# Attention beside a mixture of experts: strips in row pieces, mixes and setup moved, the last division on chip

## The chip, the cores and the metric

The kernel runs on one core of a Trainium2 chip as one launch. The metric is the time of an execution in microseconds (us) on the device; the runs are told by their median.

## The reference

```python
xn = layernorm(x)                       # x: [32, 256, 128], no scale
# attention, 16 heads of 8 channels, over sequences of 256
q = xn @ Wq + bq
k = (xn @ Wk + bk) @ Wl + bl
v = (xn @ Wv + bv) @ Wl + bl
attn = softmax(q @ k.T / sqrt(8)) @ v   # per head and sequence
# experts: 8 of them, the 2 best per token
logits = (xn @ gate_w + gate_b) / 0.9
p = softmax(logits where among the 2 best, else -inf)
e_i = gelu(xn @ w1[i] + b1[i]) @ w2[i] + b2[i]
moe = layernorm(sum_i p_i * e_i) * ln_g + ln_b
out = x + attn @ Wo + bo + moe
```

All numbers are float32. There are 8192 tokens.

## The kernel before

Each engine has a program of its own, written by hand in order, and semaphores join them. Tokens go in 16 **blocks** of 512 (two sequences). For each block b there is a **max half** and a **soft half**; TensorE's `max_half` is at L1340 and its `soft_half` at L1385, and VectorE (L1003, L1065), ScalarE (L669, L692) and SyncE (L381, L407) have functions of the same names.

*Attention.* The queries and keys of a block, each split into a high and a low part, lie in SBUF as the **strips** `Qs` and `Ks`, two buffers each: for each of four heads j of a plane 32 partitions, 24 rows of them data (rows 32j to 32j+23) and row 24 the row maximum m (in Qs) or a constant (in Ks). They are made by writing `q_hl` and `k_hl` to DRAM (`store_q`, `store_k`, L326, in a soft half two blocks ahead) and reading `q_dram` and `k_dram` back, 128 rows of 8 KB each (`load_qk`, L615, on ScalarE's queue at step i == 2 of a max half). The max half finds the row maxima of the scores in 16 units (`max_scores` L1251, `take_max` L931; six of them early, in the soft half before), turns them (`make_mT` L1243, two sides) and takes them through DRAM into row 24 of Qs (`store_m` L342, `load_m` L346). The soft half goes over 16 units n: scores with m subtracted (`soft_scores` L1278), exp (ScalarE, L667), product with the values and a column of ones (`weigh` L1291), copy to `o_sb` (`take_o` L952). The sums go to DRAM (`store_o` L352, one store per two of four planes, 128 rows), and back as denominators `den_c` and numerators `num` (`load_num` L357: four loads and one). VectorE takes the reciprocal (`recip` L958), which goes to DRAM and back spread out (`store_r`, `load_r` L368), GpSimd multiplies (`weigh_num` L533), TensorE projects (`attn_out` L1238) and VectorE adds the residual (`attn_add` L965): for block b this runs during block b+1.

*Experts.* The router runs in three groups of blocks; tokens are sent by indirect DMA from GpSimd to `xs_dram` in the order of their experts (`send` L501), in tiles of 256 rows with one expert each. A max half holds up to seven tiles, one per step i: `up` (L1324), `gelu` (ScalarE L660), `down` (L1334), `take_y` (VectorE L944); the first tile's `up` ends the soft half before. The weights of a tile lie in one of WB = 4 buffers. SyncE loads them in its fixed order:

```python
            def after_tile(q):                      # L310, shortened
                sp.wait_ge(y_done, q + 1)
                ...                                 # store y of tile q
                load_xg(q + XB)
                load_w(q + WB)                      # L291: w_buf (L296), rec_buf (L298)
```

*Finishing.* For a block c of finished tokens GpSimd gathers two expert results a token (`gather` L512, eight indirect DMAs), VectorE **mixes** them in three parts (`mix` L968), GpSimd takes the inverse deviation (`rstd2_of` L535), VectorE normalises (L996), GpSimd scales and adds in `finish_block` (L539, two operations), and SyncE stores (`store_out` L377). `COMBINE` says in which half which blocks are mixed; the order on GpSimd is in `work` (L560): finishes of the half before, sends, `weigh_num`, then rstd and gathers.

*Setup.* Block 0's strips are made first, then the router's logits for the first eight blocks (`first_logits` L1174, `turn_x` L1163) and block 0's values; SyncE's main loop and ScalarE's first `max_half` (which also writes the expert records `wrec`, `store_record` L623) follow.

## Time and profile before

| | us |
|---|---|
| three runs | 1058.63, 1059.05, 1068.97; median 1059.05 |
| profiled execution: time, span of its instructions | 1057.94, 1056.2 |
| mean granted TensorE clock in it | 0.884 |
| busy in the span: TensorE, VectorE, ScalarE, GpSimd | 849.2, 627.9, 484.7, 365.2 |
| mean busy share of the 16 DMA engines, slice by slice | 0.2 to 0.9, mostly 0.5 to 0.7 |

The span goes from the first instruction to the last. A stage is read from the first exp of a half to the first exp of the next: S is a soft half, M a max half. A clock of 1.00 in a row is the higher level of TensorE's clock (2.4 GHz), 0.50 the lower one (1.2 GHz).

### The profile page before, as it was taken

The numbers are of one execution on the slowest core, as the hardware profiler recorded it, in microseconds if no ns is written. First come the engines' busy times: TensorE is split into PE (matmuls) and PEld (weight loads), VectorE is DVE, ScalarE is ACT, GpSimd is POOL, SyncE is SP. The second block draws the span as 40 slices with busy tenths as digits, with TensorE's granted clock in tenths as the row PEclk, the third lists the DMA queues.
The fourth block names the chain that finished last, engine by engine and source line by source line (L and its number), as shares of the span: only waits on it lengthen the run. The fifth ranks groups of instructions, "written<-read, shape, count | busy, mean of one in ns | idle before, by whom it ended". The sixth has DMA issues, their size and how long they took to land.

```text
span 1056.2 us, 19383 instructions
## 1 busy us (share of the span) xinstructions
PE 849.2 (80%) x7129; PEld 607.7 (58%) x7129; DVE 627.9 (59%) x1246; ACT 484.7 (46%) x779; POOL 365.2 (35%) x369
## 2 busy tenths in 40 slices
PE   4758799788996879978898997979797978885770
PEld 4634585556855457665666766565674746643330
DVE  5585446566476534646565564646557856874771
ACT  3305466255563435536373653636464444432350
POOL 2471200055372303707062100106048176350472
PEclk9999799889998789989899998989897988956585
DMA  7496665746646456576567556467655765333231
GB/s 274 141 259 233 206 246 208 261 154 215 201 171 228 144 194 200 183 248 208 220 215 257 162 185 237 151 222 230 222 162 167 246 188 205 99 122 129 62 115 62
DMA packets 114437, 201.44 MB, mean 191 GB/s; under 512 B 20648, under 2 KB 61096, under 8 KB 110248
## 3 DMA queue, kind: packets, MB, share of 16 engines
q1 hardware_dynamic: 93336, 140.80, 39.4%
q10 hardware_dynamic: 12816, 42.62, 11.1%
q0 software_dynamic: 8192, 16.79, 5.7%
q8 instruction: 57, 0.93, 0.4%
q14 instruction: 36, 0.29, 0.1%
HBM read 124.00 MB, written 78.27 MB: 192 GB/s over the span
## 4 chain that ended last, share of the span: by engine, by line
PE 52%; DVE 22%; issue 14%; DMA 6%; POOL 4%; ACT 1%; SPq 1%; POOLq 0%; DVEq 0%; ACTq 0%
PE c_ps L1324 14%; PE ab_ps L1334 13%; DVE mx L934 8%; PE ab_ps L1291 8%; PE s_ps L1278 3%; PE s_ps L1258 2%; PE ab_ps L1142 2%; DVE o_sb L956 2%; DMA rden<-r_dram 2%; POOL xs_dram L509 1%; PE ab_ps L1301 1%; PE c_ps L1258 1%; PE ab_ps L1144 1%; PE ab_ps L1143 1%; POOL yg L521 1%
## 5 line engine op out<-in xcount | busy, mean ns | idle before, releaser
L667 ACT ACTIVATE prob<-s_ps 128x1024 f32<-128x1024 f32 x256 | 253.6, 1023 | 218.7 <-PE s_ps L1278 218.5
L934 DVE TENSOR_REDUCE mx<-s_ps 128x4 f32<-128x1024 f32 x146 | 171.2, 1215 | 107.9 <-PE s_ps L1258 107.9
L1324 PE MATMUL c_ps<-xgT,w_buf 128*128 128x256 f32 x680 | 186.8, 423 | 56.6 <-issue 46.2
L660 ACT ACTIVATE h<-c_ps,rec_buf 128x256 f32<-128x256 f32 x340 | 137.0, 471 | 204.5 <-PE c_ps L1324 204.4
L1334 PE MATMUL ab_ps<-rec_buf,h 128*128 128x128 f32 x1360 | 176.9, 286 | 11.6 <-DVE mT L942 9.9
L1324 PEld LDWEIGHTS c_ps<-xgT,w_buf 128*128 128x128 f32 x680 | 136.7, 212 | 81.7 <-issue 50.0
L1334 PEld LDWEIGHTS ab_ps<-rec_buf,h 128*128 128x128 f32 x1360 | 166.7, 200 | 17.3 <-issue 11.0
L1291 PE MATMUL ab_ps<-prob,V 128*16 128x256 f32 x2048 | 156.3, 429 | 8.5 <-DVE o_sb L956 5.7
L533 POOL TENSOR_TENSOR num<-num,rden 128x512 f32<-128x512 f32 x16 | 20.3, 1268 | 409.1 <-DMA rden<-r_dram 373.2
L934 DVE TENSOR_REDUCE mx<-c_ps 128x4 f32<-128x1024 f32 x110 | 134.2, 1220 | 13.8 <-PE c_ps L1258 13.3
L509 POOL DMA_INDIRECT xs_dram<-xn,dest x128 | 123.7, 966 | 49.1 <-issue 37.1
L521 POOL DMA_INDIRECT yg<-y_dram,dest x128 | 123.8, 967 | 40.1 <-issue 37.2
L1278 PE MATMUL s_ps<-Qs,Ks 25*128 25x256 f32 x1024 | 119.5, 352 | 16.0 <-DMA Qs<-m_dram 12.3
L1278 PEld LDWEIGHTS s_ps<-Qs,Ks 25*128 25x128 f32 x1024 | 77.0, 208 | 82.6 <-issue 41.0
L956 DVE COPY o_sb<-ab_ps 128x512 f32<-128x512 f32 x64 | 43.8, 685 | 85.8 <-PE ab_ps L1291 85.5
L1258 PE MATMUL c_ps<-Ks,Qs 24*128 24x256 f32 x440 | 64.2, 375 | 36.2 <-DVE mx L934 36.2
L1291 PEld LDWEIGHTS ab_ps<-prob,V 128*16 128x16 f32 x2048 | 49.8, 102 | 67.3 <-issue 22.7
L1258 PEld LDWEIGHTS c_ps<-Ks,Qs 24*128 24x128 f32 x440 | 39.1, 219 | 46.1 <-DVE mx L934 46.1
L948 DVE TENSOR_TENSOR ysb<-ab_ps,rec_buf 128x256 f32<-128x256 f32 x85 | 34.9, 411 | 50.5 <-PE ab_ps L1334 48.0
L1258 PE MATMUL s_ps<-Ks,Qs 24*128 24x256 f32 x584 | 46.7, 360 | 4.7 <-DVE mx L934 4.7
L527 POOL TENSOR_TENSOR xres<-xres,res_bias 128x512 f32<-128x512 f32 x16 | 20.4, 1273 | 84.6 <-DMA xres<-in_x 84.5
L1258 PEld LDWEIGHTS s_ps<-Ks,Qs 24*128 24x128 f32 x584 | 28.9, 207 | 33.9 <-issue 25.1
(157 smaller groups left out, 855.6 us busy)
## 6 DMA issues: line engine op xcount, KB each, us to landing
rec_buf<-wrec SPq DMA_DIRECT2D x85, 322.0 KB
w_buf<-in_w SPq DMA_DIRECT2D x85, 256.0 KB
o_dram<-o_sb SPq DMA_DIRECT2D x32, 512.0 KB
Qs<-q_dram ACTq DMA_DIRECT2D x15, 1024.0 KB, 5.9
Ks<-k_dram ACTq DMA_DIRECT2D x15, 1024.0 KB, 9.5
q_dram<-q_hl SPq DMA_DIRECT2D x48, 256.0 KB
k_dram<-k_hl SPq DMA_DIRECT2D x48, 256.0 KB
xg<-xs_dram SPq DMA_DIRECT2D x85, 128.0 KB, 3.8
```

The lines of the kernel that those rows point to most:

```text
L509: nc.gpsimd.indirect_dma_start(xs_dram[SLOTS[g]], bass.IndirectOffsetOnAxis(ap=dest[:, t, k:k + 1], axis=0), xn[:, t, :], None).then_inc(s ...
L521: nc.gpsimd.indirect_dma_start(yg[:, c % 2, t, k, :], None, y_dram[g], bass.IndirectOffsetOnAxis(ap=dest[:, c * T + t, k:k + 1], axis=0)). ...
L660: nc.scalar.activation(h[:, q % 2, c, :], c_ps[:, c // 2, c % 2 * TS:(c % 2 + 1) * TS], ACT.Gelu, bias=rec_buf[:, q % WB, B1 + c:B1 + c + ...
L667: nc.scalar.activation(prob[:, n % PSLOTS], s_ps[:, n % 2], ACT.Exp, scale=SCALE).then_inc(exp_done, 1)
L934: nc.vector.tensor_reduce(mx[:, 2 * s:2 * s + 2, 4 * g + j:4 * g + j + 2].rearrange("p u j -> p j u"), banks.rearrange("p j (u k) -> p j u ...
L948: nc.vector.tensor_tensor(ysb[:, q % YB, :, :], b_ps[:, 0:TS].rearrange("p (u d) -> p u d", u=2), rec_buf[:, q % WB, B2:REC].unsqueeze(1). ...
L956: nc.vector.tensor_copy(o_sb[:, g, :], a_ps).then_inc(o_out, 1)
L1258: last = nc.tensor.matmul(banks[:, d, u * SEQ:(u + 1) * SEQ], Qs[rows, b % 2, g, s * SEQ + u * P:s * SEQ + (u + 1) * P], Ks[rows, b % 2, g ...
L1278: last = nc.tensor.matmul(s_ps[:, n % 2, d, u * SEQ:(u + 1) * SEQ], Ks[rows, b % 2, g, s * SEQ + u * P:s * SEQ + (u + 1) * P], Qs[rows, b ...
L1291: last = nc.tensor.matmul(a_ps[rows, s * SEQ:(s + 1) * SEQ], V1[:, b % 2, 2 * s + u, 4 * j + g, :], prob[:, (2 * m + j // 2) % PSLOTS, j % ...
L1324: last = nc.tensor.matmul(c_ps[:, c // 2, c % 2 * TS:(c % 2 + 1) * TS], w1_buf[:, q % WB, c * P:(c + 1) * P], xgT[:, q % 2, :], start=True ...
L1334: last = nc.tensor.matmul(b_ps[:, u * P:(u + 1) * P], h[:, q % 2, c, u * P:(u + 1) * P], rec_buf[:, q % WB, W2 + c * P:W2 + (c + 1) * P], ...
```

## The change

1. **Strips.** `q_dram` and `k_dram` hold 24 rows per head and not 32. ScalarE loads the next block's strips as eight DMAs of 24 rows (192 KB each), a pair (Qs and Ks of one j) at each of steps 2 to 5; block 0's are loaded in the same pieces by SyncE. The constant row of Ks is written once, in the setup.
2. **Sums.** All four planes of `o_sb` are stored after the last `take_o`, in four DMAs of nine rows; the denominators come back in one load. The rows of `wo_sb` are permuted to fit, by four strided loads.
3. **Mixes.** Blocks 6 to 8 are mixed in max half 12 and 9 to 11 in max half 13 (before: 6 and 9 in soft halves 11 and 12), 12 in soft half 14, 13 to 15 in soft half 15. There are three gather buffers and not two; in `work` the rstds of a half's other blocks follow its first gather, and the further gathers come after them.
4. **Setup.** `make_k(0)` stands before the first logits; max half 0 is written out as `first_max_half`, with logits 4 to 7 between the max scores; side 0 of its maxes is stored and loaded ahead of side 1; the clearing of `xs_dram` and the stores of the records are moved on ScalarE.
5. **End.** The max scores of block 15 start at unit 3 of soft half 14; side 0 of the maxes of blocks 14 and 15 is turned at unit 11 (before: 14), stored and loaded ahead of the residual. The last block's sums are turned on TensorE, divided on VectorE and turned back, without DRAM.
6. The counts of tiles sent per half (`SEND`) change.

```diff
-WB, XB, YB = 4, 6, 4
+WB, XB, YB, YG = 4, 6, 4, 3
...
+RECIP_AT, STRIPS_AT = 3, 2
...
+LAST_EARLY = {3: (0, 1), 4: (3,), 5: (2,), 6: (5,), 7: (4,), 8: (7, 6), 9: (8,), 10: (9,), 11: (10,), 12: (11,), 13: (12, 13),
+              14: (15,), 15: (14,)}
...
-COMBINE = {("M", 6): (0,), ("M", 7): (1,), ("M", 8): (2,), ("M", 9): (3,),
-           ("M", 11): (4, 5), ("S", 11): (6,), ("M", 12): (7, 8), ("S", 12): (9,), ("M", 13): (10, 11),
-           ("S", 14): (12, 13), ("S", 15): (14, 15)}
-MIX_AT = {("S", 11): ((4, 7, 11),), ("S", 12): ((4, 7, 11),), ("S", 14): ((3, 5, 7), (9, 11, 13)), ("S", 15): ((0, 1, 2), (6, 8, 10))}
-SEND = {("S", 2): 8, ("M", 3): 8, ("S", 3): 8, ("M", 4): 8, ("S", 5): 6, ("S", 6): 5, ("S", 7): 5}
+COMBINE = {("M", 6): (0,), ("M", 7): (1,), ("M", 8): (2,), ("M", 9): (3,), ("M", 11): (4, 5), ("M", 12): (6, 7, 8),
+           ("M", 13): (9, 10, 11), ("S", 14): (12,), ("S", 15): (13, 14, 15)}
+MIX_STEPS = ((1, 2, 3), (3, 4, 5), (5, 6, 6))
+MIX_AT = {("S", 14): ((0, 1, 2),), ("S", 15): ((0, 1, 2), (4, 5, 6), (8, 9, 10))}
+NORM_AT = (7, 11, 14)
+SEND = {("S", 2): 9, ("M", 3): 9, ("S", 3): 9, ("M", 4): 5, ("S", 5): 6, ("S", 6): 5, ("S", 7): 5}
...
-        q_dram = dram("q_dram", [4, 32, PL, BLK])
-        k_dram = dram("k_dram", [4, 32, PL, BLK])
+        q_dram = dram("q_dram", [4, 24, PL, BLK])
+        k_dram = dram("k_dram", [4, 24, PL, BLK])
         m_dram = dram("m_dram", [2, H // 2, BLK])
-        o_dram = dram("o_dram", [4, 32, PL, BLK])
+        o_dram = dram("o_dram", [HD + 1, 4, PL, BLK])
...
-            def store_o(b, side):
-                sp.wait_ge(o_out, PL * b + 2 * side + 2)
-                planes = slice(side * PL // 2, (side + 1) * PL // 2)
-                sp.dma_start(o_dram[:, :, planes, :].rearrange("j r g n -> (j r) g n"), o_sb[:, planes, :]).then_inc(o_stored, 16)
+            def store_o(b):
+                sp.wait_ge(o_out, PL * b + PL)
+                for j in range(4):
+                    sp.dma_start(o_dram[:, j, :, :], o_sb[32 * j:32 * j + HD + 1, :, :]).then_inc(o_stored, 16)
...
             def load_num(b):
-                sp.wait_ge(o_stored, 32 * b + 32)
-                for g in range(PL):
-                    sp.dma_start(den_c[32 * g:32 * g + 32, :],
-                                 o_dram[:, HD, g, :].rearrange("j (a c) -> j a c", a=8)).then_inc(den_loaded, 16)
-                sp.dma_start(num[:, :], o_dram[:, 0:HD, :, :].rearrange("j r g n -> (r g) j n")).then_inc(num_loaded, 16)
+                sp.wait_ge(o_stored, 64 * b + 64)
+                sp.dma_start(den_c[:, :], o_dram[HD].rearrange("j g (a c) -> (j g a) c", a=8)).then_inc(den_loaded, 16)
+                sp.dma_start(num[:, :], o_dram[0:HD].rearrange("r j g n -> (r j g) n")).then_inc(num_loaded, 16)
...
-                mt0, mt1 = mt_at(b)
-                if b > 0:
-                    store_o(b - 1, 1)
+                if b == 0:
+                    for side in range(2):
+                        store_m(0, side)
+                        load_m(0, side)
+                    return
+                store_o(b - 1)
                 if b >= LAST:
                     store_m(b, 1)
                     load_m(b, 1)
-                if b > 0:
-                    load_num(b - 1)
-                for i in range(1, STEPS if b < LAST else 0):
-                    if i == mt0:
-                        store_m(b, 0)
-                    if i == mt1:
-                        store_m(b, 1)
+                load_num(b - 1)
+                if b >= LAST:
+                    return
+                for i in range(1, STEPS):
+                    for side in range(2):
+                        if i == MT_STEPS[side]:
+                            store_m(b, side)
...
-                if b < LAST:
-                    load_m(b, 1)
+                load_m(b, 1)
...
-                store_o(b, 0)
-                if b + 2 < NB:
                     store_k(b + 2)
+                if LAST <= b + 1 < NB:
+                    store_m(b + 1, 0)
+                    load_m(b + 1, 0)
                 load_residual(b)
                 if FIRST[b + 1] == TILE0[1]:
                     for q in range(TILE0[1], TILE0[1] + XB):
                         load_xg(q)
                 for c in COMBINE.get(("M", b), ()):
                     store_out(c)
-                if LAST <= b + 1 < NB:
-                    store_m(b + 1, 0)
-                    load_m(b + 1, 0)
...
-            sp.wait_ge(strips_stored, 32)
-            load_qk(0)
+            load_first_qk()
+            sp.wait_ge(strips_set, 1)
+            sp.dma_start(Ks[24:P:32, :, :, :].rearrange("j a g n -> j (a g n)").bitcast(F32), minus).then_inc(ones_stored, 16)
             sp.wait_ge(dve_const, 5)
...
             max_half(0)
             load_x(2)
             sp.wait_ge(wrec_stored, WREC_DMAS)
...
             def finish_block(c):
                 pool.wait_ge(fin_norm, c + 1)
                 nc.gpsimd.tensor_tensor(fin[:, c % FINS, :, :], fin[:, c % FINS, :, :],
                                         lng_bc[:, :].unsqueeze(1).broadcast_to((P, T, D)), ALU.mult).then_inc(fin_step, 1)
+                pool.wait_ge(fin_step, 2 * c + 1)
+                if c == NB - 1:
+                    nc.gpsimd.tensor_tensor(fin[:, c % FINS, :, :], fin[:, c % FINS, :, :], xres[:, :, :], ALU.add).then_inc(last_base, 1)
+                    return
...
                 send_some(n // 2, None)
                 if (part, b) in FIRST_GATHER:
-                    gather(FIRST_GATHER[part, b])
-                    gather(FIRST_GATHER[part, b] + 1)
-                for c in COMBINE.get((part, b), ()):
+                    for c in range(YG):
+                        gather(FIRST_GATHER[part, b] + c)
+                cs = COMBINE.get((part, b), ())
+                for c in cs[:1]:
                     rstd2_of(c)
+                    gather_next(c)
+                for c in cs[1:]:
+                    rstd2_of(c)
+                for c in cs[1:]:
                     gather_next(c)
...
+            def load_qk(b, j):
+                if j == 0:
+                    act.wait_ge(q_stored, 48 * b + 48)
+                    act.wait_ge(k_stored, 48 * b + 48)
+                    if b >= 2:
+                        act.wait_ge(soft_scored, UNITS * (b - 1))
                 for strips, src in ((Qs, q_dram), (Ks, k_dram)):
-                    act.dma_start(strips[:, b % 2, :, :].bitcast(F32), src.rearrange("j r g n -> (j r) g n")).then_inc(qk_loaded, 16)
+                    act.dma_start(strips[32 * j:32 * j + 24, b % 2, :, :].bitcast(F32), src[j]).then_inc(qk_loaded, 16)
...
-                    for e in range(E):
+                    for j in range(4):
+                        load_qk(1, j)
+                    for e in range(4, E):
                         store_record(e)
...
                 for i in range(STEPS):
                     if b in (1, 2) and 0 < i < 6:
                         clear_piece(5 * b + i - 6)
...
                             take_xg(qs[i + 1])
-                    if i == 2 and b > 0 and b + 1 < NB:
-                        load_qk(b + 1)
+                    if 0 < b < LAST and STRIPS_AT <= i < STRIPS_AT + 4:
+                        load_qk(b + 1, i - STRIPS_AT)
+                if b == LAST:
+                    for j in range(4):
+                        load_qk(NB - 1, j)
...
+            clear_first()
             take_xTf(2)
             take_xTf(3)
+            for e in range(2):
+                store_record(e)
             ln1_apply(4)
...
+            for e in range(2, 4):
+                store_record(e)
             take_xTf(6)
...
+            def norm_o(g):
+                ps = c_ps[:, g % 2, :].rearrange("p (t j r) -> p t j r", t=T, j=4)
+                dve.wait_ge(o_turned, g + 1)
+                if g == 0:
+                    dve.wait_ge(q_stored, 48 * NB)
+                nc.vector.reciprocal(rec_t[:, g, :, :], ps[:, :, :, HD]).then_inc(o_step, 1)
+                dve.wait_ge(o_step, 2 * g + 1)
+                nc.vector.tensor_tensor(xo.rearrange("p t (r j g) -> p t j r g", j=4, g=PL)[:, :, :, :, g], ps[:, :, :, 0:HD],
+                                        rec_t[:, g, :, :].unsqueeze(3).broadcast_to((P, T, 4, HD)), ALU.mult).then_inc(o_step, 1)
...
+            def take_last_num():
+                dve.wait_ge(o_back, 1)
+                nc.vector.tensor_copy(num[:, :], b_ps).then_inc(num_ready, 1)
+            def add_last():
+                dve.wait_ge(wo_ps_ready, NB)
+                dve.wait_ge(last_base, 1)
+                last = fin[:, (NB - 1) % FINS, :, :]
+                nc.vector.tensor_tensor(last, b_ps.rearrange("p (t d) -> p t d", t=T), last, ALU.add).then_inc(last_added, 1)
...
                             normalize(c)
-                    if n == XG_AT and LAST <= b + 1 < NB:
+                    if n == MT_AT and LAST <= b + 1 < NB:
                         take_mT(b + 1, 0, b_ps)
+                    if b == NB - 1 and n % 4 == 1 and n > 4:
+                        norm_o(n // 4 - 1)
+                    if b == NB - 1 and n in NORM_AT:
+                        normalize(COMBINE["S", b][NORM_AT.index(n)])
                     for k, c in enumerate(cs):
...
+            def turn_o(g):
+                pe.wait_ge(o_out, (NB - 1) * PL + g + 1)
+                if g >= 2:
+                    pe.wait_ge(o_step, 2 * (g - 1))
+                for t in range(T):
+                    last = nc.tensor.transpose(c_ps[:, g % 2, t * P:(t + 1) * P], o_sb[:, g, t * P:(t + 1) * P], ident[:, :])
+                last.then_inc(o_turned, 1)
+            def turn_back(b_free):
+                pe.wait_ge(o_step, 2 * PL)
+                pe.wait_ge(*b_free)
+                for t in range(T):
+                    last = nc.tensor.transpose(b_ps[:, t * P:(t + 1) * P], xo[:, t, :], ident[:, :])
+                last.then_inc(o_back, 1)
...
+            def first_max_half(a_free, b_free):
+                def pair(i):
+                    for m in (2 * i, 2 * i + 1):
+                        if m < 2:
+                            pe.wait_ge(xTf_ready, 6)
+                        else:
+                            pe.wait_ge(max_done, m - 1)
+                        max_scores(0, m, s_ps[:, m % 2])
+                pair(0)
+                b_free = make_xT(1, b_free)
+                first_logits(4)
+                pair(1)
+                a_free = turn_x(6, a_free)
+                b_free = make_q(1, b_free)
+                first_logits(5)
+                pair(2)
+                b_free = make_k(1, b_free)
+                first_logits(6)
+                a_free = turn_x(7, a_free)
+                pair(3)
+                pair(4)
+                b_free = make_mT(0, 0, b_ps, b_free)
+                first_logits(7)
+                pair(5)
+                pair(6)
+                pair(7)
+                a_free = make_mT(0, 1, a_ps, a_free)
+                return a_free, b_free
...
                         b_free = attn_out(b - 1, b_free)
-                    if n == XG_AT and LAST <= b + 1 < NB:
+                    if n == MT_AT and LAST <= b + 1 < NB:
                         b_free = make_mT(b + 1, 0, b_ps, b_free)
+                    if b == NB - 1 and n % 4 == 0 and n > 0:
+                        turn_o(n // 4 - 1)
                 return a_free, b_free
...
             b_free = make_q(0, b_free)
             turn_x(2, s_free)
-            first_logits(0)
             b_free = make_k(0, b_free)
             turn_x(3, s_free)
+            first_logits(0)
             first_logits(1)
...
             a_free = count_slots(0, a_ps, (dve_const, 4))
             b_free = make_v(0, b_free)
-            first_logits(4)
-            turn_x(6, (xTf_ready, 3))
-            first_logits(5)
-            turn_x(7, (xTf_ready, 4))
-            first_logits(6)
-            first_logits(7)
...
             for b in range(NB):
                 a_free, b_free = max_half(b, a_free, b_free)
                 a_free, b_free = soft_half(b, a_free, b_free)
+            turn_o(PL - 1)
+            b_free = turn_back(b_free)
             attn_out(NB - 1, b_free)
```

## Rows read from the trace of the kernel before

**Rows 1.** The page's chain that ended last, shares by engine.

```profile
PE 52%; DVE 22%; issue 14%; DMA 6%; POOL 4%; ACT 1%; SPq 1%; POOLq 0%; DVEq 0%; ACTq 0%
```

**Rows 2.** List of waits: engine, line, releaser; us in total, times, longest.

```profile
PE c_ps L1324 <- issue: 46.2, 9, 6.3
```

**Rows 3.** Windows: length, busy PE, PEld, DVE, ACT, POOL, clock, DMA share, GB/s.

```profile
679.30:716.00 36.70, 31.26 (x232) 25.35 (x230) 16.26 (x20) 15.65 (x36) 1.27 (x1) 0.91 0.58 193
716.00:740.40 24.40, 21.97 (x246) 13.94 (x247) 14.87 (x18) 16.30 (x17) 16.50 (x17) 1.00 0.71 234
777.30:810.80 33.50, 25.27 (x246) 15.41 (x247) 20.25 (x45) 16.55 (x17) 26.86 (x27) 0.85 0.53 169
844.90:879.00 34.10, 25.30 (x248) 15.41 (x247) 20.26 (x45) 16.54 (x17) 26.89 (x27) 0.85 0.57 177
1027.40:1056.20 28.80, 3.13 (x24) 2.14 (x24) 5.87 (x11) 0.03 (x1) 7.58 (x6) 0.59 0.21 66
698.30:704.00 5.70, 3.40 (x8) 2.52 (x8) 0.00 (x0) 0.84 (x2) 0.00 (x0) 0.50 0.98 364
```

**Rows 4.** Timeline of TensorE, blocks 2, 10 and 11: start, duration, work [idle before].

```profile
200.88 3.75 PE L1324 MATMUL c_ps<-xgT,w_buf 128*128 128x256 f32 x8 [6.28 <-issue]
...
700.60 3.75 PE L1324 MATMUL c_ps<-xgT,w_buf 128*128 128x256 f32 x8 [5.28 <-issue]
...
761.88 3.75 PE L1324 MATMUL c_ps<-xgT,w_buf 128*128 128x256 f32 x8 [5.46 <-issue]
```

**Rows 5.** Timeline of the issuing queues, block 10's max half.

```profile
684.86 2.79 SPq L360 DMA_DIRECT2D den_c<-o_dram  x4
...
689.04 0.35 ACTq L621 DMA_DIRECT2D Qs<-q_dram  x1
...
690.49 0.35 SPq L296 DMA_DIRECT2D w_buf<-in_w  x1
```

**Rows 6.** DMA from 691.5 to 698.3: queues, and issues with KB each.

```profile
DMA packets 498, 2.41 MB, mean 354 GB/s; under 512 B 44, under 2 KB 106, under 8 KB 249
...
q10 hardware_dynamic: 273, 2.03, 81.5%
...
q1 hardware_dynamic: 224, 0.37, 15.8%
...
rec_buf<-wrec SPq DMA_DIRECT2D x2, 322.0 KB
...
w_buf<-in_w SPq DMA_DIRECT2D x2, 256.0 KB
```

**Rows 7.** Timeline of SyncE's queue and TensorE in block 12.

```profile
834.51 0.34 SPq L296 DMA_DIRECT2D w_buf<-in_w  x1
...
840.35 1.89 PE L1324 MATMUL c_ps<-xgT,w_buf 128*128 128x256 f32 x8
```

**Rows 8.** Timeline of TensorE in the setup.

```profile
41.03 0.41 PE L1144 MATMUL ab_ps<-wv_lo,xT 128*128 128x128 f32 x1
...
51.95 0.81 PE L1258 MATMUL s_ps<-Ks,Qs 24*128 24x256 f32 x8
...
81.64 0.81 PE L1278 MATMUL s_ps<-Qs,Ks 25*128 25x256 f32 x8 [5.33 <-DMA Qs<-m_dram]
```

**Rows 9.** Timeline of GpSimd and SyncE's queue, halves 11 to 13.

```profile
789.34 0.95 POOL L521 DMA_INDIRECT yg<-y_dram,dest  x1 [0.30 <-issue]
...
877.12 0.98 SPq L379 DMA_DIRECT2D out<-fin  x2
...
891.66 0.36 SPq L296 DMA_DIRECT2D w_buf<-in_w  x1
```

**Rows 10.** Timeline of the end: TensorE and GpSimd.

```profile
960.35 0.81 PE L1278 MATMUL s_ps<-Qs,Ks 25*128 25x256 f32 x8 [6.17 <-DMA Qs<-m_dram]
...
1042.55 1.26 POOL L533 TENSOR_TENSOR num<-num,rden 128x512 f32<-128x512 f32 x1 [8.17 <-DMA rden<-r_dram]
...
1043.86 2.07 PE L1238 MATMUL ab_ps<-wo_sb,num 128*128 128x128 f32 x8 [15.32 <-POOL num L533]
```

232 lines of the change are left out of this document (117 added, 115 removed).

## The prediction

> **What bounds the kernel now.** I read the chain of waits first. TensorE holds half of it, VectorE a fifth, and 14% is "issue", time in which an engine waited for nothing that the profile names [rows 1]. The list of waits says where that lies: TensorE stood nine times before L1324, the first matmul of an expert tile, 46.2 us in all and 6.3 at most [rows 2]. The table of stages comes next, cut at the first exp of each half [rows 3]. Block 10's max half lasts 36.7 us with TensorE busy for 31.3 of them; its soft half lasts 24.4, while those of blocks 11 and 12, which also mix finished tokens, last 33.5 and 34.1. The tail after the last exp of all is 28.8 us in which no engine is busy for more than 7.6. So four places can give time: the nine stalls, the mixes in soft halves, the start and the end.
>
> The stall of block 10 can be followed. TensorE stood 5.28 us and then ran the first half of a tile in 3.75 us [rows 4], where an undisturbed one takes 1.89 [rows 7]; the granted clock in the stretch was 0.50, the lower level [rows 3]. The weights of that tile were issued at 690.49, 1.45 us after the first of the two loads of the next block's strips, Qs and Ks [rows 5]. From 691.5 to 698.3 the queue of those strips (q10) took 81.5% of the DMA engines' time and SyncE's queue, which carries the weights, 15.8%: 0.37 MB, against 2.03 MB of strips [rows 6]. A tile's weights alone are 256 and 322 KB [rows 6]. In block 12, later in the half than its strips, a tile ran 5.84 us after the issue of the newest weights without standing [rows 7]; block 10's would have been wanted at 695.3, 4.8 after the issue, and ran at 700.60. The strips delay the weights.
>
> **B, strips in pieces.** All nine stalls have this shape; the first and the last of them are shown beside block 10's [rows 4]. What can go is 46.2 of standing plus 9 × (3.75 − 1.89) = 16.7, together 62.9 us. In place of 2 MB at one moment come four pairs of 384 KB, one at each of steps 2 to 5. At the 354 GB/s of [rows 6] a pair takes 1.1 us over all sixteen DMA engines and 2.2 over eight. I take one weight load that is late by 1.45 us, nearer to the lower end as the present strips had nearly all engines, for each of nine blocks, 13 us, because SyncE is ahead otherwise: the four den loads, 2.79 us of issue before the tile's y, xg and weights [rows 5], become one of about 0.7, less three more issues for the o store at some 0.35 each (a plain load's issue there), so the first weights go out about 1 us earlier. Extra issues on ScalarE (six a block, 0.35 each [rows 5]) lie beside its idle time. Nothing else steps in as the bound: TensorE's 31.3 busy us less the 1.9 lost to the clock is the 29.4 that the half would then last, and VectorE has 16.3 in it [rows 3]. B = −62.9 + 13 = **−50**, between −24 (a late load at three steps) and −63.
>
> The Trainium skill, "DMA: Bandwidth & Descriptors", section "Queues, rings and completion order", says that each engine takes turns between queues packet by packet; by that, large strip packets against smaller weight packets give the uneven shares seen, and pieces with the same packets still take their turns, only shorter. The trace agrees in the shares, 81.5 against 15.8 [rows 6]. The same page's section "Why a DMA increments its semaphore by 16 and not by 1" has a DMA use the largest number up to 16 that divides its outermost sizes: 12 engines for 24 rows, an estimate of 1.45 us a pair. No run here shows that yet, and the sum doesn't use it.
>
> **A, setup.** Block 0's value projection ends at 41.4 and its first max scores begin at 51.95, behind four more blocks of router logits [rows 8]. The change lets the scores begin there and puts the logits between them. VectorE's sixteen maxes then set the pace, so at most 10.5 us are gained, less some of what VectorE owes the router in that time. The reload of the row maxes, for which TensorE stood 5.33 at 81.64 [rows 8], is split, and side 0 goes early: some 4 of the 5.3. ScalarE's record stores no longer stand as one block ahead of block 1's strips, which are not wanted before soft half 0. I take 8.5 + 4 = **−12.5**, between −8 (the router's work still delays the maxes) and −17.
>
> **C, mixes moved.** Soft halves 11 and 12 exceed soft half 10 by 9.1 and 9.7 us [rows 3]. The mix in them goes; what stays is that VectorE's normalising waits for an rstd on GpSimd that is queued behind one gather, eight issues of 0.95 with 0.3 between, ten us [rows 9]. I take −6.5 and −5.5, and −2.5 for max half 12, where a third mix is added, but a gather at the half's start and a normalising go. Against it stands a new wait. After max half 12 GpSimd's queue holds weigh_num, rstd(6), gather(9), rstd(7), rstd(8), gather(10), gather(11), and only then three finishes of two operations each: at 1.26 an operation of this size [rows 10] and ten us a gather that is 1.3 + 1.3 + 1.2 + 10 + 2.3 + 20 + 8 = 44 us. SyncE's store_out(6) waits for the finish at the end of soft_half(12), and that half will last 28.6, so SyncE stands until 15.5 us into max half 13, which begins at 879.0 before [rows 3]; before, the same store went out at 877.12, 1.9 ahead of it [rows 9]. Behind it in SyncE's queue are store_o(12), the den and num loads, the first y and the weights of the fifth tile. These went out at 891.66, 12.7 into the half [rows 9], and will 10 us later (17.4 for the hold, less the 6.4 that store_o waited for its own data, and 1 of issue): a stall of some 10, of which I count 7, as the first four tiles then run without the den, num and weight loads beside them. C = −6.5 − 5.5 − 2.5 + 7 = **−7.5**, between −15 (no hold) and +3 (10 here and 7 more at the same wait one block on).
>
> **D, the end.** In front of soft half 14 TensorE stood 6.17 us for the reload of maxes [rows 10]; side 0 is now stored and loaded five units earlier: −6.1. Behind the last exp TensorE stands 15.32 us, while the o rows go through DRAM, reciprocal and GpSimd's product at 1042.55, until the output projection at 1043.86 [rows 10]. On chip it takes two more TensorE groups like that projection (2.07 each, [rows 10]), reciprocal, product and copy on VectorE, and waits behind the mixes and normalisings of 13 to 15 that now lie in VectorE's queue, for whose rstds GpSimd stands behind weigh_num(14); I allow 9.4, so −5.9 (between −10 and +1). The small rest of blocks 13 to 15 nets to nothing. D = **−12**, between −5 and −18.
>
> The new send counts and the ones row of Ks written once cost nothing that I can find: sends end long before they are wanted, and the ones row is one store in the setup, under max half 0's maxes.
>
> **Sum.** −12.5 − 50 − 7.5 − 12 = −82. The profiled execution took 1057.94 (span 1056.2), so 975.9; the median of the runs lies 1.1 higher: **977**.
>
> **Rivals.**
> 1. *The pieces still hit three tiles.* Weights for the tiles at steps 4, 5 and 6 are issued in the same steps as pieces, so three loads of 1.45 us late a block are 39 us; B = −24, time 1003. For it: nothing keeps a piece from lying ahead of a load. Against: once SyncE isn't late, a load is issued as soon as its buffer is free, three tiles ahead.
> 2. *The stall is total traffic.* After the strips had passed, from 698.3 to 704, the DMA engines were still 0.98 busy [rows 3]. If the load moved in these steps is what counts, only the 0.5 MB of unused strip rows help, 1.4 us a block at 354 GB/s: B = −13, time 1014. Against: that traffic was itself the backlog.
> 3. *SyncE isn't held, or held harder.* C is −15 or +3: 970 or 988, inside the range.
> 4. *Slower: a DMA of 24 rows runs on few engines.* One engine moves 354/16 = 22 GB/s, so a pair takes 17.4 us divided by their number. From four engines downwards, 4.3 us a pair, it fills a tile's step (29.4 over seven tiles, 4.2), and the weights' share on these engines is late at each step. Two further stalls of 5.3 + 1.9 in each of nine blocks would leave the present one and add 7 a block at the least: +63, with the −32 of the rest 1090. For it: no DMA before has 24 outer rows. Against: rows as long as those of the present strips, and as many engines free. The skill's rules table on the same page, "Rules for kernel authors", speaks against the change with this mechanism: at least 1 MiB over 128 partitions for bandwidth, and an outermost size that is a multiple of 16. No run here shows it for 24 rows.
>
> **How the numbers follow.** Forecast 0.62, rival 1 0.15, rival 2 0.07, rival 3's ends 0.07, rival 4 0.05, and 0.04 for strips, end and setup all failing to give (about 1055). The terms' bounds added as independent errors (4.5, 16, 10, 7) give ±20 around 977; to leave out no more than two in ten the range reaches on to rival 1: **956 to 1005**. One per cent is 10.6 us, about what a measurement of this kernel tells from no change. Only rival 4 is slower by that (0.05), the last case is within it (0.04), all others are faster (0.91).
>
> **What would show it.** B is right if TensorE's waits before L1324 nearly vanish and max halves 5 to 11 last 29 to 32; wrong if three short waits stand in each. C is right if soft halves 11 and 12 last 27 to 29 and max half 13 near 38 with a store_out ahead of a late store_o on SyncE; A if the first exp comes near 70; D if soft half 14 starts without a wait and the tail lasts near 23. A pair of strips in flight over 3 us would announce rival 4.

## The result, and the profile after

| | before | after |
|---|---|---|
| median of five runs, us | 1059.05 | 1018.29 |
| profiled execution: time, span, us | 1057.94, 1056.2 | 1012.08, 1010.3 |
| mean granted TensorE clock in it | 0.884 | 0.871 |

The ratio is 0.9594, with a 95% interval of 0.9546 to 0.9642: faster by 4.1%, some 41 us, where 82 were forecast. The time lies above the forecast range. The profiled executions differ by 45.9 us, and all stage readings in this section compare these two. Of the runs told of further down, the profiled executions of planes, planes_unmix and fourth_unmix_weights were 1 to 2% slower than these kernels' other runs, so their stages are, if anything, too long. The two mean clocks can't be compared: the profile's first entry of the clock is at 94.0 us before and at 13.1 after, and the time ahead of it counts as 1.00.

The chain of what ended last, shares by engine, kernel after (before: [rows 1]):

```profile
PE 52%; DVE 19%; issue 12%; DMA 8%; POOL 4%; SPq 3%; ACT 1%; POOLq 0%; DVEq 0%; ACTq 0%
```

"Issue" fell by two points only. The list of TensorE's waits, kernel after, in us: total, times, longest ([rows 2]):

```profile
PE c_ps L1389 <- issue: 36.6, 17, 9.0
...
PE s_ps L1321 <- DMA Ks<-k_dram: 8.1, 1, 8.1
```

L1389 is the first matmul of an expert tile, L1324 before. It stood nine times for 46.2 us; it now stands 17 times for 36.6. So the waits became shorter and more frequent, and did not vanish. Of the 36.6 us, 24.0 stand in the nine max halves that had stalled before; 3.5 stand in max half 12 and 9.0 in max half 13, which had none. The last line is new: the first max scores wait for block 0's strips.

The table of stages, kernel after, with the columns of [rows 3]: max half 10, soft halves 10, 11 and 12, max half 13, soft half 13, the tail, and four us inside max half 10:

```profile
639.90:673.40 33.50, 30.65 (x232) 25.10 (x230) 16.23 (x20) 15.60 (x35) 1.27 (x1) 0.95 0.68 178
673.40:697.90 24.50, 22.05 (x249) 13.99 (x247) 14.91 (x19) 16.33 (x17) 16.50 (x17) 1.00 0.69 223
734.10:764.90 30.80, 23.77 (x246) 14.66 (x247) 16.92 (x26) 16.32 (x17) 23.19 (x23) 0.89 0.60 188
797.90:829.50 31.60, 23.85 (x247) 14.73 (x247) 20.36 (x45) 16.33 (x17) 23.23 (x24) 0.89 0.60 179
829.50:868.10 38.60, 27.33 (x207) 21.68 (x205) 24.01 (x48) 13.63 (x30) 12.77 (x12) 0.87 0.52 137
868.10:913.40 45.30, 36.73 (x271) 21.79 (x274) 33.30 (x65) 15.91 (x16) 32.72 (x33) 0.60 0.27 80
994.50:1010.30 15.80, 5.98 (x40) 3.60 (x32) 6.10 (x13) 0.01 (x1) 6.43 (x6) 0.61 0.20 66
651.90:655.90 4.00, 3.97 (x33) 3.21 (x31) 2.26 (x3) 1.97 (x5) 0.00 (x0) 1.00 0.97 266
```

Max and soft half 13 of the kernel before, which were not shown, in the same table:

```profile
879.00:910.20 31.20, 28.66 (x207) 22.46 (x205) 25.07 (x52) 13.56 (x30) 9.37 (x9) 0.89 0.56 194
910.20:948.80 38.60, 33.04 (x270) 19.16 (x270) 27.43 (x42) 16.01 (x16) 23.73 (x23) 0.65 0.30 97
```

Cut by stage in this way, the 45.9 us divide as follows. The nine max halves that held stalls (2 and 4 to 11, **the nine** from here on) last 294.3 us together, 325.7 before: −31.4. The first exp comes at 76.2, not 82.5: −6.3. Soft half 11 to soft half 13 give −2.7 − 1.0 − 2.4 + 7.4 + 6.7 = +8.0. From max half 14 to the end: 96.9, 107.4 before, −10.5. The rest is −5.7, of which soft half 4 has −4.9; in the runs below, with the same counts of tiles sent, that half lasted from 29 to 36 us, so I don't read it as an effect of the change.

**What is left of the stall.** The timeline of the queues and of TensorE in max half 10, kernel after: start, us, work, idle time before it ([rows 4, 5] before):

```profile
642.78 2.48 SPq L366 DMA_DIRECT2D o_dram<-o_sb  x4
...
648.45 0.35 SPq L370 DMA_DIRECT2D den_c<-o_dram  x1
...
649.60 0.30 ACTq L640 DMA_DIRECT2D Qs<-q_dram  x1
...
651.45 0.34 SPq L306 DMA_DIRECT2D w_buf<-in_w  x1
...
658.60 3.49 PE L1389 MATMUL c_ps<-xgT,w_buf 128*128 128x256 f32 x8 [2.73 <-issue]
```

The fifth tile still waits 2.73 us and then runs mostly at the lower clock (0.55 on average from 658.6 to 662.0): 3.49 us for what takes 1.89 elsewhere. Two things are to be seen. SyncE is not early: the four o stores take 2.48 us to issue, the den load goes out only when they have landed, and the weights leave 11.55 us into the half, 11.19 before [rows 5]. And with one pair of strips in flight, beside the weights, the DMA engines are 0.97 busy at 266 GB/s (last row of the table), not the 354 of [rows 6]. The DMA view of the 3 us from 649.6, when the half's first pair of strips was issued, has for their queue packets, MB and share:

```profile
q10 hardware_dynamic: 38, 0.22, 20.7%
```

That is 0.22 of the pair's 0.39 MB. So a pair is over 3 us in flight, the sign that the prediction had set for rival 4; but the two faster kinds of piece below show it too (planes 0.21 and fourth_rows 0.20 of 0.52 MB in such 3 us), so it doesn't tell a slow piece from another.

**What was held at block 13.** SyncE's waits from 815 to 860, kernel after, and then the timeline of GpSimd, SyncE and TensorE there:

```profile
SPq L391 <- POOL fin L559: 14.6, 3, 10.2
```

```profile
837.33 5.57 SPq L391 DMA_DIRECT2D out<-fin  x3
...
841.23 1.27 POOL L559 TENSOR_TENSOR fin<-fin,xn 128x512 f32<-128x512 f32 x1
...
842.95 2.60 SPq L366 DMA_DIRECT2D o_dram<-o_sb  x4
...
852.23 0.34 SPq L306 DMA_DIRECT2D w_buf<-in_w  x1
...
856.14 3.70 PE L1389 MATMUL c_ps<-xgT,w_buf 128*128 128x256 f32 x8 [9.04 <-issue]
```

The three finishes come on GpSimd behind two more gathers, the third ends 13.0 us into the half that began at 829.5, the store of the sums follows, and the fifth tile's weights leave 22.7 us into it (12.7 before, [rows 9]); TensorE stands 9.04 us.

### The profile page after: what moved, and what is told of

The parts are those of the page before. It is cut to its first block, busy times and chain, and to the rows that moved or that the text cites. A ratio compares the mean times of both kernels' runs of the same rounds, so it can differ in the third digit from the quotient of the medians.

```text
span 1010.3 us, 19506 instructions
## 1 busy us (share of the span) xinstructions
PE 830.6 (82%) x7149; PEld 595.4 (59%) x7149; DVE 627.3 (62%) x1254; ACT 484.1 (48%) x779; POOL 362.2 (36%) x368
## 3 DMA queue, kind: packets, MB, share of 16 engines
q10 hardware_dynamic: 12528, 34.24, 12.5%
## 4 chain that ended last, share of the span: by engine, by line
PE 52%; DVE 19%; issue 12%; DMA 8%; POOL 4%; SPq 3%; ACT 1%; POOLq 0%; DVEq 0%; ACTq 0%
PE c_ps L1389 13%; PE ab_ps L1399 13%; PE ab_ps L1356 7%; DVE mx L962 7%; PE s_ps L1343 3%; PE s_ps L1321 3%; PE ab_ps L1203 2%; DVE o_sb L984 2%; PE c_ps L1321 2%; POOL xs_dram L520 2%; PE ab_ps L1366 1%; PE ab_ps L1205 1%; PE ab_ps L1204 1%; POOL yg L532 1%; PE ab_ps L1310 1%
## 5 line engine op out<-in xcount | busy, mean ns | idle before, releaser
L1389 PE MATMUL c_ps<-xgT,w_buf 128*128 128x256 f32 x680 | 175.3, 403 | 46.9 <-issue 36.6
L1399 PEld LDWEIGHTS ab_ps<-rec_buf,h 128*128 128x128 f32 x1360 | 165.2, 198 | 15.5 <-issue 9.3
L1389 PEld LDWEIGHTS c_ps<-xgT,w_buf 128*128 128x128 f32 x680 | 129.5, 201 | 70.8 <-issue 42.1
L984 DVE COPY o_sb<-ab_ps 128x512 f32<-128x512 f32 x64 | 43.9, 685 | 78.3 <-PE ab_ps L1356 78.3
L1321 PEld LDWEIGHTS c_ps<-Ks,Qs 24*128 24x128 f32 x440 | 39.2, 219 | 43.2 <-DVE mx L962 43.0
L1321 PE MATMUL s_ps<-Ks,Qs 24*128 24x256 f32 x584 | 43.0, 351 | 12.1 <-DMA Ks<-k_dram 8.1
L1321 PEld LDWEIGHTS s_ps<-Ks,Qs 24*128 24x128 f32 x584 | 26.3, 199 | 36.4 <-issue 30.6
```

Of the source, the lines that this page charges most:

```text
L984: nc.vector.tensor_copy(o_sb[:, g, :], a_ps).then_inc(o_out, 1)
L1321: last = nc.tensor.matmul(banks[:, d, u * SEQ:(u + 1) * SEQ], Qs[rows, b % 2, g, s * SEQ + u * P:s * SEQ + (u + 1) * P], Ks[rows, b % 2, g ...
L1389: last = nc.tensor.matmul(c_ps[:, c // 2, c % 2 * TS:(c % 2 + 1) * TS], w1_buf[:, q % WB, c * P:(c + 1) * P], xgT[:, q % 2, :], start=True ...
L1399: last = nc.tensor.matmul(b_ps[:, u * P:(u + 1) * P], h[:, q % 2, c, u * P:(u + 1) * P], rec_buf[:, q % WB, W2 + c * P:W2 + (c + 1) * P], ...
```

## The experiments

Each edit was made on the changed kernel if nothing else is said. The table gives for each run the median, the ratio to the kernel before with its 95% interval, and from its profiled execution the sum of the nine, max half 13, soft half 13 (all in us) and the total of the waits before a tile's first matmul that the list puts down to issue. The waits are those of all halves; in every kernel whose max half 13 lasts over 36 us, 7 to 12 us of them stand there. In fourth_burst another 35.2 us of these waits are put down to the load of `rec_buf` by name, and in burst_step0 27.8 to `xgT`. The nine of the kernels with pieces of neighbouring rows spread over steps 2 to 5 lie between 294 and 304 us; a difference of less than 10 in that column says nothing.

| run | median | ratio | nine | M13 | S13 | waits |
|---|---|---|---|---|---|---|
| after | 1018.29 | 0.959 [0.955, 0.964] | 294.3 | 38.7 | 45.3 | 36.6 |
| spread_only | 1049.67 | 0.982 [0.974, 0.990] | 294.3 | 30.2 | 38.5 | 24.3 |
| weights_first | 1016.92 | 0.955 [0.948, 0.962] | 302.3 | 36.3 | 44.9 | 34.0 |
| rows32 | 1024.39 | 0.963 [0.953, 0.972] | 304.2 | 38.5 | 45.2 | 38.6 |
| finish_first | 1017.05 | 0.955 [0.948, 0.961] | 303.0 | 26.5 | 46.9 | 29.4 |
| early_pairs | 1029.63 | 0.971 [0.963, 0.979] | 308.7 | 40.3 | 43.9 | 45.3 |
| burst_step0 | 1024.40 | 0.959 [0.947, 0.971] | 306.8 | 37.4 | 44.9 | 23.4 |
| burst_step2 | 1118.06 | 1.054 [1.046, 1.062] | 372.9 | 40.8 | 45.2 | 123.4 |
| burst_rows32 | 1102.04 | 1.041 [1.028, 1.054] | 363.5 | 41.6 | 43.0 | 112.4 |
| planes | 994.65 | 0.943 [0.933, 0.952] | 284.0 | 39.5 | 45.9 | 25.1 |
| unmix | 1005.15 | 0.945 [0.938, 0.953] | 296.9 | 28.1 | 39.1 | 29.0 |
| planes_unmix | 988.63 | 0.938 [0.929, 0.947] | 287.5 | 27.4 | 40.3 | 20.0 |
| clear_early | 1020.21 | 0.957 [0.949, 0.966] | 297.5 | 38.5 | 45.5 | 36.7 |
| planes_unmix_clear | 985.48 | 0.927 [0.920, 0.934] | 286.8 | 26.6 | 39.8 | 18.0 |
| planes_unmix_weights | 975.87 | 0.917 [0.908, 0.926] | 276.4 | 26.5 | 39.8 | 9.2 |
| all_four | 979.77 | 0.923 [0.919, 0.928] | 274.8 | 26.5 | 41.4 | 12.1 |
| fourth_rows | 1001.06 | 0.941 [0.928, 0.953] | 282.4 | 39.5 | 45.8 | 22.2 |
| fourth_burst | 1038.72 | 0.981 [0.971, 0.990] | 318.4 | 40.2 | 43.1 | 13.6 |
| fourth_unmix_weights | 975.73 | 0.917 [0.908, 0.925] | 274.1 | 26.5 | 39.2 | 8.9 |

### The strips alone, and the order of SyncE

**spread_only**: the kernel before, with nothing but its strips (rows 32j to 32j+31 of Qs and Ks) in four pairs at steps 2 to 5.

```diff
-                    if i == 2 and b > 0 and b + 1 < NB:
-                        load_qk(b + 1)
+                    if 2 <= i < 6 and b > 0 and b + 1 < NB:
+                        load_qk(b + 1, i - 2)
```

> The kernel before with one edit: the next block's strips come as eight loads of 32 rows (256 KB each), a pair at each of steps 2 to 5, still 2 MB in all; stores of the sums, mixes, setup and end as before. Theory: it is the moment of the traffic that makes the stall, so max halves 5 to 10 fall from 34.6 to 39.1 us to some 32, and the nine stalls (46.2 us) to a third: about 1025. Rival: the 0.5 MB of unused rows and the fewer den loads did it in the changed kernel; then the max halves stay within 1.5 us of before and the time within 12 us of 1059.

The nine lose the same 31.4 us as in the whole change, with SyncE's old order and 32 rows: the strips give them, and the new stores and loads of the sums nothing that can be measured on top. The time shows less than that: 1.8% under the kernel before, with an interval of 1.0 to 2.6%, where about 1025 us was expected. In the profiled execution other stages take 25 of the 31.4 us back, among them soft halves 1 and 3 (4.0 and 6.8 us longer than before), the first exp (4.2), soft halves 11 and 12 (4.4 together) and max half 14 (3.9). Whether the pieces cause that was not followed up. The setup gets no faster (first exp at 86.7), and max and soft half 13, at 30.2 and 38.5, are no longer than before's 31.2 and 38.6, which shows that another part lengthens them in the change.

**weights_first**: the first tile's y, xg and weights ahead of the den load on SyncE.

```diff
+                if b < LAST:
+                    after_tile(qs[0])
                 load_num(b - 1)
...
-                    if i <= len(qs) - 1:
+                    if 2 <= i <= len(qs) - 1:
                         after_tile(qs[i - 1])
```

> The changed kernel with SyncE's first after_tile of a max half (y store, xg load, weights of the fifth tile) put ahead of the den and num loads. Theory: what is left of the stalls comes from SyncE, which stands 5.7 us for the o store before it issues those weights, 11.5 us into the half; they then go out near 8, the waits before L1389 fall from 36.6 us to under 12, max halves 5 to 10 from 31.7 to 33.5 to about 30, and the time to some 995. Rival: the pieces of the strips hold the weights up wherever they are issued; then the waits stay above 25 us and the time within 8 us of the changed kernel's 1018.

The time is that of the change, and the nine still hold 23.6 us of waits, 24.0 in the change. In max half 10 the weights go out 8.95 us into the half and the fifth tile no longer waits; the sixth and the seventh now do, 1.71 and 0.90 us. So by itself the earlier issue moves the waits and doesn't end them; SyncE's order is not the only thing that makes the weights late.

### What makes a pair of pieces slow

**rows32**: pieces of 32 rows instead of 24, with the constant row stored to DRAM first, as in the kernel before; the runs with 32 rows below do the same. **burst_step2**, **burst_rows32**: all eight pieces at step 2, with 24 and with 32 rows. **early_pairs**: a pair at each of steps 0 to 3 (`STRIPS_AT = 0`). **burst_step0**: all eight at step 0. The edits of rows32 and of burst_step2 (burst_step0 has i == 0):

```diff
-  act.dma_start(strips[32*j:32*j + 24, b % 2, :, :].bitcast(F32), src[j])
+  act.dma_start(strips[32*j:32*j + 32, b % 2, :, :].bitcast(F32), src[j])
...
-                    if 0 < b < LAST and STRIPS_AT <= i < STRIPS_AT + 4:
-                        load_qk(b + 1, i - STRIPS_AT)
+                    if 0 < b < LAST and i == 2:
+                        for j in range(4):
+                            load_qk(b + 1, j)
```

> The changed kernel with strip pieces of 32 rows and not 24 (256 KB each, constant row stored to DRAM first as in the kernel before). Theory: pieces of 24 rows use only part of the DMA engines, which is why block 0's strips took 13 us; with 32 rows they land in about 8, the first max scores start near 39 and not 43.7 and the first exp near 72 and not 76.2, and the waits of the max halves get no longer: 4 to 8 us faster than the changed kernel. Rival: the rate is set by what else is in flight, so a third more bytes takes longer: first exp at 77 or later, max halves 0.5 us longer each, 5 us slower.

> The changed kernel with all eight pieces of the next strips issued at step 2 of a max half, 1.5 MB at one moment. Theory: spreading over steps is the whole gain of the strips; max halves 5 to 10 go back to 35 to 36 us (0.5 MB less than before), waits before L1389 to 45 us or more, and the time to 1040 to 1050. Rival: smaller pieces, 24 rows and one den load gave it; then max halves stay at 32 to 34 and the time within 8 us of 1018 to 1022.

> The changed kernel with pieces of 32 rows (256 KB), all eight at step 2: beside the burst of 24-row pieces it changes the rows alone, beside the kernel before the cut of 2 MB into eight. If 24 rows are slow because fewer DMA engines share them, 32 rows pass like the two loads of before, near 350 GB/s in 6 us, the stalls are 5 us each and the time 1040 to 1055. If a load that reaches only a quarter of the partitions is slow whatever its rows, the burst takes 10 us or more at some 210 GB/s, the stalls stay near 10 us and the time is 1100 to 1130.

> The changed kernel with the pairs issued at steps 0 to 3 and not 2 to 5. Theory: in steps 2 to 5 the DMA engines are full (0.86 to 0.97 busy at 250 to 270 GB/s), so a pair beside each weight load always makes some tile wait, whichever it is; in the first 8 us of a max half they are 0.18 to 0.39 busy. Two pairs then run there, the waits before L1389 fall from 36 us by a half, max halves 5 to 10 to 30 or 31, time near 1000. Rival: weights are late because of SyncE's chain of o store and den alone; then nothing changes, or the pairs delay the o store and it gets worse by 5 us.

> The changed kernel with all eight pieces issued at step 0. By the theory of free DMA time at the start of a half, 1.5 MB pass in about 5 us before the first weights are issued at 11 us: waits before L1389 under 12 us, max halves 29 to 31, time 990 to 1000. By the theory that only pieces help, it is like the burst at step 2: 1040. If the o store is delayed by the burst (it goes out 3 us into the half), den and weights go out later by up to 5 us and the gain is lost: 1018.

24 or 32 rows makes no difference that can be measured, spread or in a burst. The burst does: the same strips at the same step as in the kernel before, and the nine last 363.5 us with 32 rows, 325.7 with two loads of 128 rows. Pieces of this kind cost time; spreading them wins more than that back. Going earlier is no cure, where the first theory of either expectation had some 1000 us: pairs from step 0 on leave the nine at 308.7, and a burst at step 0 at 306.8.

**planes**: pieces of one plane g over all 128 rows (256 KB, 2 KB a row), at the same steps; block 0's strips as two whole loads. The edit, shown against rows32:

```diff
-  act.dma_start(strips[32*j:32*j + 32, b % 2, :, :].bitcast(F32), src[j])
+  act.dma_start(strips[:, b % 2, j, :].bitcast(F32), src.rearrange("j r g n -> (j r) g n")[:, j, :])
```

> The changed kernel with the strips cut by planes and not by rows: four pairs at steps 2 to 5, each load 128 rows of 2 KB (256 KB), and block 0's strips in the two whole loads of the kernel before. Theory: row pieces hold the engines at about 0.6 of the rate of whole loads; planes pass at the whole rate, the waits before L1389 fall from 36 us under 15, max halves 5 to 10 to 29 to 31, block 0's strips land in 7 us and not 13, the first exp comes near 71, and the time is 15 to 25 us below the changed kernel. Rival: what counts is the moment and the total; then waits and max halves are as in the changed kernel, or longer for a third more bytes in shorter packets.

Same bytes and steps as rows32, and 3% faster; the nine fall to 284.0. But number of rows and length of a row changed together, and so did which rows a piece takes.

**fourth_rows**, **fourth_burst**: 32 rows of 8 KB again, but every fourth one, spread as in the change or in a burst at step 2. The edit, again against rows32:

```diff
-  act.dma_start(strips[32*j:32*j + 32, b % 2, :, :].bitcast(F32), src[j])
+  act.dma_start(strips[j:P:4, b % 2, :, :].bitcast(F32), src.rearrange("j r g n -> (j r) g n")[j:P:4])
```

> The changed kernel with pieces of 32 rows, but a piece takes every fourth row of the strips (rows j, j+4, j+8, ...) and not 32 neighbouring ones; bytes, rows, length of a row, step and number of DMAs are those of the run with 32 neighbouring rows (1024.4 us, waits before the first matmul of a tile 38.6 us, max halves 6 to 10 of 31.6 to 36.4). Theory: what makes a piece slow is which rows it goes to; 32 neighbouring rows share part of the way into SBUF, rows spread over all 128 do not. Then max halves 6 to 10 come to 30 to 32, the waits to 20 to 28 and the time to some 995 to 1005, as with pieces of one plane over 128 rows. The Trainium skill, SBUF - State Buffer, section Door 1: The DMA port swizzle, says that the ports which a transfer reaches follow from its partition numbers, and that 32 neighbouring partitions reach half of them. Rival: what counts is that a DMA has few rows, or that its rows are 8 KB long; then nothing changes, 1017 to 1030.

> The same pieces of every fourth row, all eight issued at step 2, beside the run that issues all eight pieces of 32 neighbouring rows there (1102.0 us, waits 112.4 us, max halves 6 to 10 of 40.4 to 41.1). Theory: the pieces then reach what the two loads of 128 rows reached before, so max halves 6 to 10 come to 35 to 38, the waits to 45 to 70, the time to 1040 to 1070. Rival (few rows in a DMA, length of a row, or eight DMAs at once): 1090 to 1110, max halves stay at 40 or more.

This settles that it is which rows a piece takes. With number of rows, bytes, row length, steps and number of DMAs unchanged, taking every fourth row brings the nine from 304.2 to 282.4 spread, and from 363.5 to 318.4 in a burst, where before's two whole loads have 325.7. The DMA view of the burst in max half 10, burst_rows32 from 731 to 741: packets and rate, then each queue's packets, MB and share of the 16 engines' time:

```profile
DMA packets 685, 2.28 MB, mean 228 GB/s; under 512 B 129, under 2 KB 257, under 8 KB 487
...
q10 hardware_dynamic: 293, 1.61, 72.5%
q1 hardware_dynamic: 391, 0.66, 31.0%
```

The same view, fourth_burst from 677.5 to 683.5:

```profile
DMA packets 651, 1.85 MB, mean 309 GB/s; under 512 B 115, under 2 KB 259, under 8 KB 515
...
q10 hardware_dynamic: 202, 1.11, 58.4%
q1 hardware_dynamic: 449, 0.74, 36.1%
```

In both the engines are nearly full (the two queues' shares add up to 103.5% and 94.5%). Neighbouring rows move 1.61 MB in 7.25 us of all engines' time (72.5% of 10 us), 222 GB/s; every fourth row 1.11 MB in 3.50 (58.4% of 6 us), 317 GB/s. SyncE's queue, which carries the weights beside them, moves 0.66 MB in 3.10 us (213 GB/s) in the one and 0.74 in 2.17 (341 GB/s) in the other. Over the whole span of the spread runs it is the same, in the strips' queue on the pages of rows32 and then fourth_rows:

```profile
q10 hardware_dynamic: 14256, 42.63, 15.5%
```

```profile
q10 hardware_dynamic: 14256, 42.63, 13.3%
```

The same packets and bytes take 15.5% of 1023.9 us in the one, 269 GB/s, and 13.3% of 995.7 in the other, 322. So in these runs DMAs of neighbouring rows fill the engines without using their rate, and slow what runs beside them. The Trainium skill, "SBUF — State Buffer", section "Door 1: The DMA port swizzle", says that the partition numbers decide which of 16 ports a transfer reaches, so that 64 neighbouring partitions are no faster than 32, which reach eight; by its table every fourth partition reaches all. These runs agree in the direction: 222 against 317 is a ratio of 0.70, where half of the ports would by themselves make a half, an estimate from that page. That it is the ports was not measured separately, and one rival stands: a piece of every fourth row also reads other places in DRAM, 32 rows each 32 KB from the next in place of 256 KB in one run, and no run changes the one without the other. Against it speaks that a tile's `w_buf` load is 256 KB in one run as well, and SyncE's queue, which carries such loads, moves at 341 beside fourth_burst's pieces. The rule that the prediction weighed, from the Trainium skill's page "DMA: Bandwidth & Descriptors", section "Why a DMA increments its semaphore by 16 and not by 1" (the largest number of engines up to 16 that divides the outermost sizes), does not explain it: 32 divides by 16 and is as slow as 24.

### The mixes

**finish_first**: in max half 13, GpSimd's finishes ahead of the second and third gather.

```diff
                 for c in COMBINE.get(earlier, ()):
                     finish_block(c)
+                if part == "S":
+                    for c in COMBINE.get(earlier, ())[1:]:
+                        gather_next(c)
...
-                for c in cs[1:]:
-                    gather_next(c)
+                if part == "S":
+                    for c in cs[1:]:
+                        gather_next(c)
```

> The changed kernel with GpSimd's finishes of a half's blocks put ahead of the second and third gather. Theory: SyncE's store_out(6) stands for those finishes until 13 us into max half 13; now they end about 20 us earlier, the fifth tile of max half 13 no longer waits 9 us, and that half falls from 38.7 to about 31; soft half 13 from 45.3 by 1 to 5, as y stores and weights are on time: 8 to 12 us faster. Rival: the wait of the fifth tile comes from VectorE's third mix; then max half 13 stays above 36.

Its timeline at max half 13, which begins at 842.5:

```profile
840.14 1.61 SPq L391 DMA_DIRECT2D out<-fin  x3
...
845.37 2.48 SPq L366 DMA_DIRECT2D o_dram<-o_sb  x4
...
853.49 0.34 SPq L306 DMA_DIRECT2D w_buf<-in_w  x1
...
853.97 1.89 PE L1393 MATMUL c_ps<-xgT,w_buf 128*128 128x256 f32 x8
```

The store of the blocks goes out ahead of the half, the weights 11.0 us into it, and no tile stands for more than 0.3 us: max half 13 falls from 38.7 to 26.5. That the finishes held SyncE there is shown. The time as a whole does not move, where 8 to 12 us were expected: soft half 13 stays at 46.9, and in the profiled execution soft half 11 is 4.9 and the nine are 8.7 longer.

**unmix**: mixes 6 and 9 back in soft halves 11 and 12, with the gathers to fit.

```diff
-("M", 12): (6, 7, 8), ("M", 13): (9, 10, 11),
+("S", 11): (6,), ("M", 12): (7, 8), ("S", 12): (9,), ("M", 13): (10, 11),
...
```

> The changed kernel with the mixes of blocks 6 and 9 put back into soft halves 11 and 12, gathers following the mixes as three buffers allow. Theory: the moved mixes cost 8 us in sum; max half 13 falls from 38.7 to 31 to 33 us and soft half 13 from 45.3 to 39 to 41 (no third mix on VectorE at the border), soft halves 11 and 12 rise by 2 to 4 each: 8 us faster. Rival: the moved mixes gain as they were meant to and the loss of block 13 comes from elsewhere (24-row strips of block 14, the earlier maxes); then the time rises by 5 us or more.

1.4 points faster than the change. Max half 13 is back at 28.1 and soft half 13 at 39.1, 16.8 us less; soft halves 11 and 12 last 62.0 together, with the mixes in them, and 62.4 in the change without. In the table's runs that spread pieces over steps 2 to 5 of the changed kernel, the two last 60 to 68 us without these mixes (63 on average) and 62 to 66 with them (64). So moving the mixes bought nothing that can be measured, and it cost both halves 13.

Why it bought nothing, the waits in soft half 11 tell. VectorE's longest in the kernel before (777.3 to 810.8), and in the kernel after (734.1 to 764.9) VectorE's and TensorE's:

```profile
DVE fin L975 <- DMA yg<-y_dram,dest: 4.8, 1, 4.8
```

```profile
DVE fin L1067 <- POOL rstd L548: 4.0, 1, 4.0
...
PE ab_ps L1356 <- DVE o_sb L984: 4.9, 1, 4.9
```

Before, VectorE stood for the gathered rows of the mix. Now it stands for an rstd that GpSimd makes only behind a gather of ten us, and TensorE stands for VectorE's copy to `o_sb` behind that; in soft half 12 the two stand 3.5 and 5.4 us. In unmix VectorE stands 4.6 us for the same rstd in soft half 11. One wait took the place of the other.

What the move cost in soft half 13, which finish_first left, is seen at the border, on VectorE, GpSimd and TensorE, kernel after:

```profile
869.49 0.88 DVE L1043 TENSOR_SCALAR fin<-yg,gates 128x128 f32<-128x128 f32 x4
...
870.90 1.12 DVE L1048 SCALAR_TENSOR_TENSOR fin<-yg,gates,fin 128x128 f32<-128x128 f32 x4
...
873.45 0.42 DVE L976 TENSOR_TENSOR ysb<-ab_ps,rec_buf 128x256 f32<-128x256 f32 x1
...
873.93 0.48 PE L1203 MATMUL ab_ps<-wv_hi,xT 128*128 128x128 f32 x1 [2.89 <-DVE ysb L976]
...
875.86 1.03 POOL L532 DMA_INDIRECT yg<-y_dram,dest  x1 [5.32 <-DMA y_dram<-ysb]
...
890.12 3.16 DVE L1067 TENSOR_SCALAR fin<-fin,mv,rstd 128x128 f32<-128x128 f32 x12
```

The third mix lies between VectorE's maxes and `take_y` of the last tile. TensorE waits 2.89 us behind it for its bank; the y store, and GpSimd's next gather behind that, start late; and VectorE later normalises three blocks in a row. It is 33.3 us busy in this half, 27.4 before.

### The setup

**clear_early**: `clear_first()` on ScalarE back ahead of the first layernorm, as before.

```diff
+            clear_first()
             ln1_apply(0)
...
-            clear_first()
             take_xTf(2)
```

> The changed kernel with the clearing of xs_dram (3 MB) issued ahead of the first normalising, as in the kernel before, and not at 13.4 us. Theory: at its new place it fills the DMA engines from 14 to 25 us, so block 0's q and k stores land at 30.7 and the strips are no earlier than before although the k product is; with the clearing early they are stored by 26, the first max scores start near 39 and not 43.7, the first exp near 71: 4 to 6 us faster. Rival: the row pieces alone set that time; the first max scores stay at 43 and the time as it is.

The timeline of the loads of block 0's strips and of the first max scores, first the kernel after (with the clearing), then clear_early, planes and weights_first:

```profile
13.40 0.62 ACTq L625 DMA_DIRECT2D xs_dram<-prob  x1
...
30.72 0.38 SPq L351 DMA_DIRECT2D Qs<-q_dram  x1
...
43.67 0.81 PE L1321 MATMUL s_ps<-Ks,Qs 24*128 24x256 f32 x8 [8.08 <-DMA Ks<-k_dram]
```

```profile
28.72 0.38 SPq L351 DMA_DIRECT2D Qs<-q_dram  x1
...
40.89 0.81 PE L1321 MATMUL s_ps<-Ks,Qs 24*128 24x256 f32 x8 [1.52 <-DMA Ks<-k_dram]
```

```profile
38.62 0.81 PE L1322 MATMUL s_ps<-Ks,Qs 24*128 24x256 f32 x8 [1.32 <-DMA Ks<-k_dram]
```

```profile
40.41 0.81 PE L1323 MATMUL s_ps<-Ks,Qs 24*128 24x256 f32 x8 [3.21 <-DMA Ks<-k_dram]
```

These can't be compared as they stand, because one setup takes two courses. That of weights_first is the setup of the kernel after, and so are those of finish_first, early_pairs, unmix, burst_step0 and burst_step2. In after, early_pairs, unmix and burst_step0 TensorE's clock rose to the higher level at some 13 us and fell again at some 20; its 128x128 transposes took 270 to 273 ns there. ScalarE's first record stores went out at 20.8 to 21.7, block 0's strips were loaded from 30.6 to 30.9, the first scores came at 43.5 to 44.7 and the first exp at 76.0 to 76.8. In weights_first, finish_first and burst_step2 the clock did not rise (415 to 421 ns); the record stores went out at 24.2, the strips were loaded from 27.8 to 28.0, the scores came at 40.4 to 41.2 and the exp at 71.6 to 72.4. So the executions in which TensorE was faster early are some 4 us later at the first exp. The record stores that then go out 3 us sooner, beside the strips' stores, may be the reason; no run tests that.

The clock in the rows hides this. The table of stages from the first scores to the first exp, kernel after and weights_first:

```profile
43.70:76.20 32.50, 23.18 (x130) 18.04 (x130) 24.04 (x25) 1.22 (x3) 24.56 (x27) 0.50 0.71 195
```

```profile
40.40:71.60 31.20, 23.22 (x130) 18.09 (x130) 24.04 (x25) 1.17 (x2) 23.57 (x26) 1.00 0.72 196
```

TensorE is busy for 23.2 us in both, with the same 130 matmuls, and the eight matmuls of the first scores take 0.81 us in all four runs shown. The profile of weights_first has no entry of the clock before 83.2 us, and time without one counts as 1.00; its transposes take 415 to 421 ns up to the first exp, as they do at 0.50.

On like courses the rest can be read. clear_early had the early rise, and its scores at 40.9 come some 3 us ahead of the four that had it: the moved clearing, which lies in front of the strips' stores, costs them that there. Two loads over 128 rows in place of eight row pieces save 2 to 4 us: 40.6 and 41.1 (planes_unmix_weights, planes_unmix) for 43.5 to 44.7 with the rise, 38.6 (planes) for 40.4 to 41.2 without. With these two loads the early clearing gives no more than 1 us (all_four 40.0 with the rise, planes_unmix_clear 39.5 without). The time of clear_early does not show 3 us.

### Together

**planes_unmix**, **planes_unmix_clear** (and clear_early's edit), **planes_unmix_weights** (and weights_first's), **all_four**; **fourth_unmix_weights** is planes_unmix_weights with fourth_rows' pieces.

> Planes as pieces, and blocks 6 and 9 mixed in soft halves 11 and 12. If the two causes are independent, the gains add: some 17 us of the mixes and 15 to 25 of the planes below the changed kernel, 980 to 990; if planes give nothing, 1000 to 1005.

> Pieces by planes, mixes of 6 and 9 back in soft halves, and the clearing early. If the three causes are independent, the first exp comes near 67 and the time is 4 to 6 us below that of planes and mixes alone (988.6): some 983. If the clearing only moves a wait, 988.

> Pieces by planes, mixes back, and SyncE's first after_tile ahead of the den and num loads. With row pieces this order moved the wait from the fifth tile to the sixth and seventh and took 2.6 of 36.6 us. If it was the slow pieces that then hit the later tiles, with planes the wait goes: waits before L1389 from 20 to under 10, 5 to 8 us faster than 988.6. If the DMA engines are simply full in these steps, the wait moves on again and the time stays within 4 us.

> Planes, mixes back, SyncE's first after_tile ahead of the den load, and the clearing early. Without the clearing it took 975.9. The clearing moved the first exp by 3 us in the changed kernel; if it adds up, about 973 and the first exp near 71; if the setup's time is set elsewhere once strips are whole, 976.

> Pieces of every fourth row with the mixes of blocks 6 and 9 back in the soft halves and the first tile's loads ahead of the den load, beside the same with pieces of one plane (975.9 us, waits 9.2 us). Theory: as fast within 1%, 970 to 985, waits 6 to 14. Rival: 990 to 1000, since a piece is still slow, with waits of 20 and more.

With the strips over all rows, the earlier issue does pay: the waits fall to 9.2 us, and max half 10 of planes_unmix_weights, in the table of stages, is bound by TensorE for most of its length:

```profile
621.80:652.40 30.60, 29.14 (x232) 24.03 (x230) 16.26 (x20) 15.54 (x37) 1.27 (x1) 1.00 0.71 219
```

TensorE is busy for 29.14 of 30.6 us at the higher level of its clock, near the 29.4 of the prediction, and the nine are 49.3 us below before. It and fourth_unmix_weights are the fastest, 8.3% under the kernel before and 4% under the change. The clearing adds nothing that can be measured: all_four is not faster than planes_unmix_weights.

## Why the prediction was wrong

**What bounds the kernel.** Right: nine stalls of weights behind strips. Taking both causes of the miss away (planes_unmix_weights, fourth_unmix_weights) brings the nine down by 49.3 and 51.6 us, the forecast's 50.

**B, −50 forecast, −31.4 measured.** This step failed, in two sentences. "At the 354 GB/s of [rows 6] a pair takes 1.1 us over all sixteen DMA engines": that rate was measured on loads of 128 rows, and pieces of neighbouring rows get 222 with the engines as full. Both counter-estimates priced a lower *number* of engines, and none of the rows read showed a third way. And "SyncE is ahead otherwise ... about 1 us earlier": the sum took four stores at 0.35 each, but not that the den load now waits for the last of the four to land; in block 10 the weights left 0.36 us later into the half than before. So the late load taken at 1.45 us a block was 2.7, 24.0 us of standing over the nine, and another 7.5 of the 62.9 stayed; in block 10 the tile that had waited also ran 1.6 us longer at the lower clock, which the 13 us left out. Either fault alone leaves waits in the nine: 15.9 us in planes and 13.6 in fourth_rows, 23.6 in weights_first; without both, 8.1 and 8.9. Rival 1 had the picture (a late load in several steps) and nearly the size, −24; against it stood the sentence on SyncE. Rival 4 had the mechanism, pieces that fill the engines, with a price for engines left idle; burst_rows32 shows what it is worth without spreading, +37.8 us in the nine. Rival 2, total traffic, is refuted: planes and fourth_rows move more bytes than the change and are faster.

**C, −7.5 forecast, +8.0 measured.** The hold on SyncE was right as a mechanism: weights 10.1 us later into the half for the 10 forecast, max half 13 at 38.7 for "near 38". That it fits to the us is luck. The third finish came 13.0 us into the half and not 15.5, and the landing of the four stores, the fault of B, made up for it: the den load went out 6.74 us behind the first of them, 2.97 before. Two terms failed. "The mix in them goes" was to give 6.5 and 5.5 in soft halves 11 and 12 and gave 2.7 and 2.4. The sentence on what stays, the rstd queued behind one gather, named the wait that took the place of the old one, but left 2.6 and 4.2 us for it; the two halves stay 6.3 and 7.1 over soft half 10, and TensorE stands 4.9 and 5.4 of that. Unmix shows that the mix itself was not what made those halves long. And the third mix was priced at max half 12 alone; at the border of halves 13 it delays TensorE, the gathers and the normalising, +6.7.

**A, −12.5 forecast, −6.3 measured.** Most of the gap is the later of the two courses of the setup, which this execution took. The three runs that took the other with the same setup have the first exp at 71.6 to 72.4, 10.1 to 10.9 us ahead of before's 82.5 and near the forecast 70. What the terms missed beyond that shows in weights_first: the scores begin at 40.41, 11.5 us earlier than before [rows 8], but the maxes and the router's steps between them take 3.5 us more than the maxes alone did, where 2 were allowed, and of the reload 2.9 are gained, not 4 (TensorE stands 2.47 us for side 1's, 5.33 before). In the kernel after the start gains 8.3 and the reload 1.6 (3.75 us). The size was about right; no row of the kernel before could show the later course.

**D, −12 forecast, −10.5 measured.** Right in the sum; of the places, the first. Soft half 14 starts without the wait for the maxes, and max half 14 gives −5.4. The tail gives −13.0 (15.8, better than "near 23"), but soft half 15 takes 6.8 of it back and max half 15 another 1.9: the wait behind `weigh_num(14)`, which was allowed for behind the last exp, stands in soft half 15. The kernel after there, and then the projection that ends the last division on chip:

```profile
983.68 1.28 POOL L544 TENSOR_TENSOR num<-num,rden 128x512 f32<-128x512 f32 x1 [10.69 <-DMA rden<-r_dram]
...
986.00 1.11 DVE L1067 TENSOR_SCALAR fin<-fin,mv,rstd 128x128 f32<-128x128 f32 x4 [4.33 <-POOL rstd L548]
...
1002.08 2.05 PE L1301 MATMUL ab_ps<-wo_sb,num 128*128 128x128 f32 x8 [0.87 <-DVE num L1008]
```

The forecast missed by 36 us in the profiled execution: 19 of them from B, 15.5 from C, 6 from A (some 4 of these by the course of the setup), 1.5 from D, less the 5.7 of stages that it had at nothing. The 17.4 us for a pair on one engine in rival 4 should be 17.8, which changes nothing.

## What to carry to other kernels

A rate read from a transfer over all 128 rows must not be taken for one to a block of neighbouring rows: try a prefetch cut by columns, or of every fourth row, and check the moved bytes against the engines' busy time, not the busy time alone. Where a queue runs in order, an edit is priced by what the instruction behind it waits for to land, not by issue times; and work moved off one half lies in front of someone in the next, so price it at the border too. Work that lies in a long half is not thereby the reason that it is long: look at what the engines wait for there, and let a run with the work put back tell. And before two executions are compared stage by stage, look for a stretch in which the same instructions take different times in them.

## What the runs showed of the hardware that was not expected

A row piece's price shows only in the rate, 222 against 317 GB/s at full engines; a busy share of 0.97 looks like progress and isn't.

TensorE's clock rose at some 13 us in some executions of the same setup and stayed at the lower level up to 83 us in others, and the first exp came some 4 us later where it had risen. What decides whether it rises was not found.
